# A two-attention, two-mixture network on one core: list inversion and first gathers moved into other stages, last sums moved into the experts' block

### What does this kernel compute?

```python
def ffn0(h):                                     # 14 experts, 256 -> 512 -> 256
    w, i = top2(softmax(h @ gate_w.T)); w = w / max(w.sum(-1), 1e-10)
    out = einsum('nef,efd->ned', gelu(einsum('nd,edf->nef', h, w1) + b1), w2) + b2
    return clip(h + w[:, 0:1] * out[n, i[:, 0]] + w[:, 1:2] * out[n, i[:, 1]], -100, 100)

def ffn1(h):                                     # 8 experts, 256 -> 1024 -> 256, and a shared one
    shared = new_gelu(h @ Wfc_s + bfc_s) @ Wproj_s + bproj_s
    p, i = top2(softmax(h @ Wr)); p = p / p.sum(-1)
    routed = sum(gate(p, i)[:, e:e+1] * (new_gelu(h @ Wfc[e] + bfc[e]) @ Wproj[e] + bproj[e]) for e in range(8))
    return shared + routed

x = x + xattn0(layernorm(x), ctx, ctx, bias, mask)
x = x + ffn0(layernorm(x))
x = x + xattn1(layernorm(x), ctx, ctx, mask)
x = x + ffn1(layernorm(x))
```

### Which lines change?

- mark_slots moves from POOL to DVE in both layers. In layer 0 the inversion stands behind K/V tiles 9 to 12, two chunks each, and the ranks behind tile 0 instead of 1. In layer 1 four chunks stand behind each of the shared tiles 2 to 9, and slot_rows ahead of the addition of tile 10.
- The gather buffers rows belong to the weights now and outlive the routing block; POOL issues the first two gathers at the end of its list in the routing block (gather_first), ahead of the barrier.
- The wait for the K/V stores moves from the end of route_and_project to attention1's SP list. There four fetches stand ahead of the K loads, and DVE's combines run three tiles ahead instead of five.
- The last two shared tiles are run in the experts' block of layer 1, as slots 39 and 40 of PE's loop. After the last scatter has landed, SP loads the routed outputs of all 16 tiles into w1's space. DVE sums tiles 0 to 9 as before; for tiles 10 to 15 ACT scales the two rows and POOL adds them. The last block is gone.

```diff
+ON_DVE = 10
+LOAD_ORDER = (0, 10, 1, 2, 11, 3, 4, 12, 5, 6, 13, 7, 14, 8, 9, 15)
+STORE_ORDER = (0, 1, 10, 2, 11, 3, 4, 12, 5, 13, 6, 7, 14, 8, 9, 15)
...
@@ attention1, sync @@
-            fetch(0)
-            fetch(1)
+            for b in range(4):
+                fetch(b)
             sp.wait_ge(kzero_ready, 2)
+            for i in two:
+                sp.wait_ge(c["kv_stored"][i], 16 * (B // 2))
...
@@ attention1, vector @@
-            for b in range(-5, B + 3):
+            for b in range(-3, B + 3):
...
-                if has(b + 5):
-                    combine(b + 5)
+                if has(b + 3):
+                    combine(b + 3)
...
-def mark_slots(pool, r, n, start_ready, slot_ready, inverted):
+def mark_slots(dve, r, n, slot_ready):
...
+def gather_first(pool, c, routing, moe, weights, made):
+
+    pool.wait_ge(made, 4)
+    pool.wait_ge(c["hn_stored"][moe.layer], 16 * B)
+    for n in range(2):
+        gather_rows(pool, c, routing, weights, n)
...
@@ route_and_project: sync, tensor, gpsimd, vector @@
-            for i in two:
-                sp.wait_ge(kv_stored[i], 16 * (B // 2))
...
-                if 5 <= b < 5 + len(place_chunks(r)):
-                    invert_places(pe, r, b - 5, T, place_ready, slot_ready, inverted)
+                if 9 <= b < 9 + len(place_chunks(r)) // 2:
+                    for n in (2 * (b - 9), 2 * (b - 9) + 1):
+                        invert_places(pe, r, n, T, place_ready, slot_ready, inverted)
...
-            for n in range(len(place_chunks(r))):
-                mark_slots(pool, r, n, start_ready, slot_ready, inverted)
+            gather_first(pool, c, routing, moe, weights, made)
...
                 mark_places(dve, r, n, start_ready, place_ready, inverted)
+                mark_slots(dve, r, n, slot_ready)
...
@@ shared_expert, tensor @@
-                if begins and n == 2:
-                    for i in range(len(place_chunks(r))):
+                if 2 <= n < 10:
+                    for i in range(4 * (n - 2), 4 * (n - 1)):
                         invert_places(pe, r, i, slots_of, place_ready, slot_ready, inverted)
...
@@ experts: sync, gpsimd @@
+                for i in two:
+                    sp.wait_ge(y_stored[i], 16 * ((n_slots + 1 - i) // 2))
+                for b in LOAD_ORDER:
+                    sp.dma_start(yt[b], token_outputs(c["yg"], b)).then_inc(yt_got[b], 16)
+                for b in STORE_ORDER:
+                    if b < ON_DVE:
+                        sp.wait_ge(routed_added, b + 1)
+                    else:
+                        sp.wait_ge(part_added, b - ON_DVE + 1)
+                    sp.dma_start(out[b], c["X"][:, b]).then_inc(stored, 16)
+                sp.wait_ge(stored, 16 * B)
...
+                for b in range(ON_DVE, B):
+                    if b >= SHARED_FIRST:
+                        pool.wait_ge(y_ready, n_slots + b - SHARED_FIRST + 1)
+                    for j in two:
+                        pool.wait_ge(scaled, TOPK * (b - ON_DVE) + j + 1)
+                        if j == 1:
+                            pool.wait_ge(part_step, b - ON_DVE + 1)
+                        pool.tensor_tensor(c["X"][:, b], c["X"][:, b], yt[b][:, j], ALU.add
+                                           ).then_inc(part_added if j == 1 else part_step, 1)
...
@@ experts, tensor: slot @@
                 if upto(n, n_slots - 2):
                     up(n + 1, 1 - par, (n + 1) // 2 if isinstance(n, int) else (k if par == 0 else k + 1))
+                elif n + 1 < n_all:
+                    up_tile(n + 1, 1 - par)
                 if upto(n, n_slots - 3):
                     turn(n + 2, par, k + 1)
-                down(n, par, k)
+                elif n + 2 < n_all:
+                    turn_tile(n + 2, par)
+                if upto(n, n_slots - 1):
+                    down(n, par, k)
+                else:
+                    down_tile(n, par)
...
@@ experts: scalar, vector @@
+                for b in range(ON_DVE, B):
+                    act.wait_ge(yt_got[b], 16)
+                    for j in two:
+                        act.activation(yt[b][:, j], yt[b][:, j], ACT.Copy, scale=routing["w12"][:, b, j:j + 1]
+                                       ).then_inc(scaled, 1)
...
+                add_tile(n_slots)
+                for b in range(4):
+                    add_routed(b)
+                add_tile(n_slots + 1)
+                for b in range(4, ON_DVE):
+                    add_routed(b)
```

More of the change, by code:

```diff
@@ L127, in build @@
         expert_w1(alloc(top), moe1, weights)
-        shared_expert(nc, sem, alloc, c, moe1, routing, weights, shared, 0, SHARED_FIRST)
+        shared_expert(nc, sem, alloc, c, moe1, routing, weights, shared)
         end_phase()
-        experts(nc, sem, alloc, c, moe1, routing, weights)
-        end_phase()
-        shared_expert(nc, sem, alloc, c, moe1, routing, weights, shared, SHARED_FIRST, B, out)
+        experts(nc, sem, alloc, c, moe1, routing, weights, shared, out)
         end_phase()
@@ L1244, in expert_w2 @@
         "b2": keep("b2", [P, moe.E * D]),
+        "rows": keep("rows", [P, 2, D]),
+        "rows_loaded": [nc.alloc_semaphore(f"rows_loaded{moe.layer}_{i}") for i in range(2)],
         "loaded": nc.alloc_semaphore(f"weights_loaded{moe.layer}"),
@@ L1742, in experts @@
-def experts(nc, sem, alloc, c, moe, routing, weights):
+                dve.wait_ge(bias_added, n + 1)
+                dve.tensor_tensor(c["X"][:, n], c["X"][:, n], Y[n % 2][:, 0:D], ALU.add).then_inc(y_added, 1)
+            route_slots(dve, c, moe, routing, r, R, step, iotas_ready, diff_ready, e2_ready, both_ready, ranks_done,
+                        start_ready)
+            for n in range(N):
+                if 2 <= n < 10:
+                    for i in range(4 * (n - 2), 4 * (n - 1)):
+                        mark_places(dve, r, i, start_ready, place_ready, inverted)
+                        mark_slots(dve, r, i, slot_ready)
+                if n == 10:
+                    slot_rows(dve, routing, r, slots_of, inverted, made)
+                add_shared(n)
@@ L1747, in experts @@
+def experts(nc, sem, alloc, c, moe, routing, weights, shared=None, out=None):
     FC, E, n_slots = moe.FC, moe.E, moe.slots
+    n_all = n_slots if out is None else n_slots + B - SHARED_FIRST
     CF = PIECE // P
@@ L1753, in experts @@
         wp = [sb(f"wp{i}", [P, DC, PIECE]) for i in two]
-        rows = [sb(f"rows{i}", [P, D]) for i in two]
+        rows, rows_loaded = [weights["rows"][:, i] for i in two], weights["rows_loaded"]
         xT = [sb(f"xT{i}", [P, DC, P]) for i in two]
@@ L1763, in experts @@
         T, HB, Y = bank[0:2], bank[2:6], bank[6:8]
-        rows_loaded = [sem(f"rows_loaded{i}") for i in two]
         wp_ready = sem("wp_ready")
@@ L1787, in scatter @@
                     ).then_inc(y_stored[n % 2], 16)
-            pool.wait_ge(c["hn_stored"][moe.layer], 16 * B)
-            for n in range(AHEAD):
+            for n in range(2, AHEAD):
                 gather(n)
@@ L1846, in _ @@
             paired(pe, n_slots, slot)
+            for n in range(n_slots, n_all):
+                slot(n, n % 2, n // 2)
         @block.scalar
```

189 lines of the change are left out of this document (92 added, 97 removed).

### What does the profiler show before the change?

The page is one execution under the profiler, slowest core; times in us unless marked ns, Lnnn a source line. Parts: engine busy times, 40 slices in busy tenths (PEclk is TensorE's granted clock), DMA queues, the critical chain, the costliest instruction groups (busy, mean ns, idle before and its releaser), DMA issues. The chain is left out here.

```text
span 1076.5 us, 25284 instructions
## 1 busy us (share of the span) xinstructions
PE 956.8 (89%) x7420; PEld 845.0 (78%) x7421; DVE 487.9 (45%) x2031; ACT 500.8 (47%) x1425; POOL 435.9 (40%) x586
## 2 busy tenths in 40 slices
PE   2899999687999999449999799997999999999956
PEld 2677877476899999337777589996999999999955
DVE  3677777541334333159998563001232233233215
ACT  2577777222343334139989551442444344344312
POOL 2777775244355555235555255001232232232210
PEclk9899999888899999769999886999999999999988
DMA  5955654276122222125221099000011110111107
GB/s 176 280 175 183 195 167 123 59 254 220 53 70 68 68 73 69 50 80 161 85 67 49 22 340 324 1 1 19 26 37 37 34 38 35 34 39 34 30 19 234
DMA packets 101321, 108.52 MB, mean 101 GB/s; under 512 B 9065, under 2 KB 87547, under 8 KB 100987
## 3 DMA queue, kind: packets, MB, share of 16 engines
q1 hardware_dynamic: 92272, 85.15, 24.8%
q0 software_dynamic: 8064, 22.03, 6.4%
q10 hardware_dynamic: 906, 0.37, 0.1%
HBM read 86.02 MB, written 21.50 MB: 100 GB/s over the span
## 5 line engine op out<-in xcount | busy, mean ns | idle before, releaser
L1821 PEld LDWEIGHTS experts_bank<-xT,wp 128*128 128x128 f32 x1968 | 236.7, 195 | 8.9 <-issue 4.8
L1821 PE MATMUL experts_bank<-xT,wp 128*128 128x128 f32 x1968 | 237.5, 278 | 3.9 <-DVE wp L1880 3.9
L1863 ACT ACTIVATE Hn<-experts_bank,vecT 128x128 f32<-128x128 f32 x312 | 114.3, 367 | 172.9 <-PE experts_bank L1821 154.4
L1785 POOL DMA_INDIRECT token_outputs<-yb,dst x84 | 91.9, 1094 | 211.7 <-DVE yb L1891 211.7
L1780 POOL DMA_INDIRECT rows<-token_rows,src x84 | 89.6, 1067 | 176.3 <-SPq L1750 94.0
L1831 PE MATMUL experts_bank<-w,Hn 128*128 x624 | 142.6, 382 | 0.0
L1891 DVE TENSOR_TENSOR yb<-experts_bank,b 128x256 f32<-128x256 f32 x84 | 35.7, 425 | 213.2 <-PE experts_bank L1831 213.2
L1880 DVE COPY wp<-w 128x1024 f32 x123 | 88.2, 717 | 96.2 <-PE experts_bank L1821 95.1
L1831 PEld LDWEIGHTS experts_bank<-w,Hn 128*128 128x128 f32 x624 | 115.5, 190 | 16.1 <-issue 0.2
L1863 ACT ACTIVATE hid<-experts_bank,vecT 128x128 f32<-128x128 f32 x180 | 66.0, 367 | 107.9 <-PE experts_bank L1821 98.2
L1831 PE MATMUL experts_bank<-w,hid 128*128 x360 | 85.0, 379 | 0.0
(11 more groups left out here) (255 smaller groups left out, 1463.2 us busy)
## 6 DMA issues: line engine op xcount, KB each, us to landing
fs<-in_fside_Bx16xSxS_dram SPq DMA_DIRECT2D x32, 512.0 KB, 4.1
w<-in_L_ffn_w_dram SPq DMA_DIRECT2D x28, 512.0 KB, 5.2
y<-token_outputs SPq DMA_DIRECT2D x32, 256.0 KB, 3.5
w<-in_L_ffn_Wfc_dram SPq DMA_DIRECT2D x8, 1024.0 KB
w<-in_L_ffn_Wproj_dram SPq DMA_DIRECT2D x8, 1024.0 KB
ctx<-in_ctx_dram SPq DMA_DIRECT2D x32, 128.0 KB, 4.2
token_rows<-Hn SPq DMA_DIRECT2D x32, 128.0 KB, 2.9
keys_values<-WT SPq DMA_DIRECT2D x16, 256.0 KB, 2.8
```

The lines of the kernel that those rows point to most:

```text
L1785: pool.indirect_dma_start(out=c["yg"], out_offset=bass.IndirectOffsetOnAxis(ap=routing["dst"][:, n:n + 1].bitcast(U32), axis=0), in_=yb[n ...
L1821: last = pe.matmul(HB[f % 4][:, 0:P], piece[:, i, (f % CF) * P:(f % CF + 1) * P], xT[par][:, i], start=(i == 0), stop=(i == DC - 1))
L1863: act.activation(hid[par][:, f], HB[f % 4][:, 0:P], moe.act, bias=bias).then_inc(hid_ready, 1)
```

### What were the times without the change?

| what | value |
|---|---|
| median of 3 runs | 1078.89 us (1078.38 to 1079.13) |
| profiled execution | 1078.38 us, span 1076.5 us, mean granted clock 0.94 |
| busy share | PE 89%, PEld 78%, DVE 45%, ACT 47%, POOL 40% |
| DMA | 108.52 MB, mean 101 GB/s |
| layer 0's routing block | 206.2 to 263.7 us, PE busy 45.85 of 57.5 |
| attention1 | from 454.2 us |
| shared stage with routing | 620 to 744.5 us, PE busy 121.42 of 124.5 |
| last block | 1049.6 to 1076.5 us, PE busy 17.41 of 26.9 |

### Did it help?

Change in run time: -3.6%.

The changed kernel took 1039.34 us (median of 4 runs, 1038.13 to 1040.20) against 1078.64 for the kernel before (4 runs), a ratio of 0.9637 with an interval of 0.962 to 0.9654.

What follows compares the result with a forecast made beforehand. TensorE, busy 89% of the span, was taken as the bound, with gains only where it waits or runs slowly. A 8.2 + B 4.0 + C 14.9 + D 5.2 = 32.3 us off 1078.4 gave 1046, range 1040 to 1054.

Steps and rivals of the forecast that it cites:

- A: Layer 0, K/V loop to first expert matmul: 8.2 us won from loop 2.2, K/V store wait 1.7 and hand-over 4.3.
- C: Layer 1, shared stage and hand-over: 14.9 us won, 10.7 from spreading the 32 inversion chunks by fours, 4.2 from hand-over.
- the two stretches of experts: Expert blocks after their first up matmul: layer 0 forecast 0 us, layer 1 to the last scatter 4.0 us lost.
- rival four: Layer 1's shared stage: four chunks behind each of eight tiles also drop the clock, costing 46 us, time 1092; chance 0.03.
- both hand-overs: Waits before each layer's first expert up matmul: gathers issued earlier win 4.3 us in layer 0 and 4.2 in layer 1.
- B: Start of the second attention: four fetches ahead of K loads and fewer combines before first statistics win 4.0 us, bounds 3-5.
- The give-back of 1.6 in tiles 6 to 8: Layer 0's K/V loop: tiles now without a chunk are held by loads at 2.6 us each, returning 1.6 us.
- The K/V store's wait: End of layer 0's routing block: SP no longer waits for the last K/V store, 1.7 us won.
- D: Tail after the last scatter: loads start without a block end between, 5.2 us won including the scatter coming 4.0 later.
- One, exclusion: Tail: DVE and POOL sums block each other on the shared port, tail gain only 1.9 us, time 1049.3; chance 0.17.
- Two, a fixed cost at POOL's block end: About 7 us after any indirect DMA, not 73 ns each; layer 0's barrier held 4 us longer, 1050; chance 0.12.
- Three, a better tail: POOL's 5.7 us passes beside the loads, which run at 384 GB/s; tail gain 10.4 us, time 1041; chance 0.10.

### Why the prediction missed, point by point

**The step that failed** is the sizing of the terms from idle time alone. A, C and the two stretches of experts were worked out as waits that go or stay, with the matmuls behind them at one speed; the forecast used the clock only for the row of 32 chunks and for rival four. The runs showed that TensorE came out of the removed waits, in the K/V loop and at both hand-overs, at the 1.2 GHz level. This is shown for 2.0 us of projection in the K/V loop and for a part of the transposes at the hand-overs. In the profiled execution the first up matmuls of both layers won about 2 more, but the same matmuls vary as much from one execution to the next where nothing about them differs, so it stays open how much of that is the change. The rest of the miss is a term marked down without need (B) and smaller things, chance among them.

- *A, 8.2, measured 10.5.* The K/V loop gave 3.9 and not 2.2 (52.73 from the first counter to the last projection before, 48.84 after); the run with POOL's marks puts 3.9 back, and its rows show the half-clock projection behind the wait that the forecast left uncounted, 4.58 where 2.55 is usual, 2.0. The forecast's 3.9 for wait and chunk was 0.2 too high: it took the first chunk's length, 1.91, and the next instruction starts 1.70 behind it. The give-back of 1.6 in tiles 6 to 8 was about right: PE waits for context there. The K/V store's wait gave about 1.5 of the 1.7. The hand-over gave 5.1 and not 4.3, because the two transposes cost 0.63 together and not 0.69 each. A part of that is the clock too: in the kernel before with TensorE kept busy the pairs of layer 1 take 0.44 each (745.21 and 746.38), so about 0.5 of the 0.75 is the lower level (an estimate from these rows).
- *Layer 0's experts, 0, measured 0.5.* The clock fell at their start with either wait. Over all nine profiles without filling the first 32 up matmuls took 5.22 to 6.64, so 0.5 is within what executions differ by; with filling they took 3.81 in all three profiles, and the kernel before won 2.8.
- *B, 4.0, measured 4.9.* I had marked it down for four fetches on one queue at once. The first combine starts 2.81 behind the first fetch, 2.74 before, so there was next to nothing to mark down; the undone order costs 4.6 of start.
- *C, 14.9, measured 17.1.* From the up at 642.03 to the block's end 11.0 went, forecast 10.7. That number was near (the row cost 18.1 and not 18.2, since the first chunk starts at 649.28 and a tile without chunks is 7.25), but the reason given, the clock in a row of narrow matmuls, is only part of it: the marks set the pace of the row, and in fours they are ready when TensorE comes. The hand-over gave 5.1, not 4.2, for the reason in A. The last 0.95 lies ahead of tile 2, the first pair of ups at 8.18 instead of 9.12; this pair took 8.2 to 9.8 over all profiles here, so it is chance and not the change.
- *D, 5.2, measured 6.8.* The tail itself was right to 0.1: 27.46 against 27.5, POOL's end of 7.1 against 7.2, and with POOL out of it the tail is 3.4 shorter, which shows that POOL's block end set it. The last scatter was 2.4 later and not 4.0, because the first 64 ups took 7.38 instead of 8.91. This is the clock again, but also luck: with the same wait they took 8.74 to 10.09 in three of six profiles.

**The rivals.** One, exclusion: the port is shared, as the rows of the tail show, 0.83 to 0.95 for a sum beside a POOL addition, once 1.06, and 0.48 in the run with DVE alone. The sharing cost the split its profit, since 20 sums beside POOL took as long (1014.78 to 1029.97) as 32 alone (1017.63 to 1032.97), but that was hidden by loads and POOL's end, so the time that the rival gave did not come. The exclusion was not whole: from 1023.63 to 1027.33 four additions of POOL and four sums of DVE pass in 3.7, and at 0.73 and 0.48 in turn they would take 4.84. By the Trainium skill's rule of an exclusive lock ("SBUF — State Buffer", section "SBUF: two separate sides") they would go in turn; the rows stay below that. Two, a fixed cost at POOL's block end: refuted by layer 0's hand-over, where the block starts 3.6 behind the last gather (254.35 to 257.98 on ACT), and by the run with more gathers. Three, a better tail: no, D's mechanism was as forecast. Four did not come.

The range failed with the sum. Its lower end came from rival three, a tail that didn't happen, and the terms' own upper bounds were not added up in it (A 10.0, B 5.0 and C 15.4 with D's 5.2 would have been 35.6, or 1043): I treated misses of the terms as if they would cancel. All of them went the same way, and A and C passed their bounds. That the clock helped in the first pair of ups and at layer 1's hand-over in this execution is luck.

### What carries over to other kernels?

A wait that TensorE loses is worth more than its length where the rows behind it run at the lower level: look at the granted clock in a window behind each wait, and add what the slow rows cost, unless the wait that stays is enough for the clock to fall, as at layer 0's hand-over. Such terms move together, so the range must move with them. When a row of small matmuls is slow, look at who makes its inputs before blaming the clock. Unread transposes in a wait that can't be removed bought 6 us in the kernel before; in the changed kernel they gave the lowest median together with the sums on DVE, and alone nothing that can be told. Work that shares a port with another engine (sums on DVE beside POOL) should be counted at its measured length beside it. At a block's end, count what POOL pays for its indirect DMAs, and let POOL reach that end early.

### What did the runs show of the hardware?

- After an equal short wait (1.71) the clock fell in some executions and not in others: the first 64 ups of layer 1 took 7.38 in three of the profiles with that wait and 8.74 to 10.09 in three others. With transposes in the wait they took 7.38 in all three profiles that had them. The Trainium skill says in "TensorE: Matmul & The Clock Gate", section "Part 1: The HAM clock gate (the "warmup" mystery)", that the number of slow matmuls varies from run to run of one kernel; these rows, one profile each of six kernels alike in that place, agree. At layer 0's hand-over the first 32 ups took 3.81 in the three profiles with transposes in the wait, and 5.22 to 6.64 in the nine without.
- POOL's block end after indirect DMAs costs 73 to 84 ns for each DMA of the block, also when all have landed long before: 7.1 from POOL's last addition to the end of the span, 18 us after the last scatter had landed.
- A row of 32 narrow chunks (128x39) that come 0.41 apart, because TensorE waits for DVE's marks, takes the granted clock from 1.00 to 0.50, while groups of four, 0.22 apart, between wide matmuls leave the up behind them at full speed (3.82).
